# Normalising for sixteen LayerNorms: from VectorE to ScalarE, in a two-layer gated transformer on one Trainium2 core

## Chip, cores and metric

The kernel runs on one core of a Trainium2 chip. The metric is the device time of one execution in microseconds (us). TensorE (PE in the profile) multiplies, VectorE (DVE), ScalarE (ACT) and GpSimd (POOL) do the rest, and SyncE (SP) and ScalarE issue DMA transfers. Each engine works through its own program in order; semaphores order the engines against each other.

## What is computed

The input is four batches of 512 tokens of width 256, with a context of the same shape. Four gated blocks follow, each on a LayerNorm of what stands before it:

```python
def _layernorm(x, axis=-1, eps=1e-05):
    m = jnp.mean(x, axis=axis, keepdims=True)
    v = jnp.var(x, axis=axis, keepdims=True)
    return (x - m) / jnp.sqrt(v + eps)

x = x + tanh(g_xattn[0]) * one_head_causal_cross_attention(_layernorm(x), ctx, ...)
x = x + tanh(g_ffn[0])   * linear_on_fp6_block_grid(_layernorm(x), weight, bias)
x = x + tanh(g_xattn[1]) * cross_attention_16_heads(_layernorm(x), ctx, ...)
x = x + tanh(g_ffn[1])   * two_layers_local_attention_and_gated_mlp(_layernorm(x), ...)
```

## The kernel before

The work has two halves. The first (phase A, up to about 604 us) computes the first three blocks for the four batches and the LayerNorm ahead of the fourth block; the second (phase B) runs the two local-attention layers. The change is in the first half alone.

A batch is held as four tiles of 128 tokens (TT = 4) by 256 columns. The core of the first half is the stream of the 16-head attention: 64 steps per batch. In a step, TensorE makes one 128x512 block of scores (`x_s`, line 1699), VectorE takes the maximum of each row (line 1309), and 23 steps behind, TensorE makes the transposed scores with the maximum already taken off (`x_st`, line 1719), ScalarE takes the exponential (line 992), and every fourth step TensorE multiplies by the values (line 1732). Scores and transposed scores have two PSUM banks each, so `x_s` of one step waits for the maximum two steps earlier, and `x_st` for the exponential two steps earlier. Where a batch's heads end, the next batch's follow.

Between the steps of batch b stands, piece by piece, the preparation of batch b+1 and the finishing of batch b-1. One list of steps, `sequence_a()`, gives the order for all engines; `chain()` (lines 76 to 90) lists the pieces and `SLOTS` (line 47) says behind which stream step each one stands. Every engine runs the handlers that it has for the listed steps, in that order. The opening prepares batch 0 with no stream beside it.

Each batch has four LayerNorms, named here by their steps:

- s0 (`("s", "norm", c, 0)`, slot 1): of the input, for the first block.
- s1 (`("s", "norm", c, 1)`, slot 27): for the fp6 linear. Its consumers: VectorE's block maxima and scales (`s_scale`, slot 28, lines 1171 to 1175) and GpSimd's bias addition (line 782).
- p (`("p", "xn", c)`, slot 49): for the 16-head attention's queries. Consumers: TensorE's transposes (`p_xt`, slots 51 and 52), GpSimd's bias addition (line 809).
- y (`("x", "yn", b)`, slot 38): for the second half, stored to DRAM by SyncE.

In each, VectorE takes the statistics (`layer_stats`, lines 1141 to 1149: four `bn_stats`, four `bn_aggr`), GpSimd adds the epsilon and raises to the power -1/2 (`reciprocal_root`, lines 760 to 763), and VectorE normalises with four instructions (line 1153). The step for the statistics stands before the step for the normalising in the list, with stream steps between them. In the second half the LayerNorm is already normalised on ScalarE (`f_hn`, line 1091), with a negated mean from VectorE (line 1500) and a product from GpSimd (line 859).

Of the kernel before, what the change touches and what calls it, by code (L numbers as in the profile page):

```python
# [22 lines left out]
ACT = mybir.ActivationFunctionType  # L23
# [4 lines left out]
TT = SEQ // P  # L28
# [217 lines left out]
def build(nc, io, phases="ABC"):  # L246
    with ExitStack() as ctx:
# [155 lines left out]
        s_meanvar = signal("s_meanvar", 2)  # L403
        s_vareps = signal("s_vareps", 2)
        s_rstd = signal("s_rstd", 2)
# [23 lines left out]
        p_meanvar = signal("p_meanvar", 1)  # L429
        p_vareps = signal("p_vareps", 1)  # L430
        p_rstd = signal("p_rstd", 1)
# [5 lines left out]
        y_meanvar = signal("y_meanvar", 1)  # L437
        y_vareps = signal("y_vareps", 1)
        y_rstd = signal("y_rstd", 1)
# [301 lines left out]
        def _(pool):  # L741
# [22 lines left out]

            if "A" in phases:
# [8 lines left out]
                def s_ln(it, n):  # L774
                    pool.wait_ge(s_meanvar.sem, s_meanvar.at(it, n + 1))
                    reciprocal_root(s_vareps, s_rstd, it, n + 1, meanvar[:, :, 1], vareps[:], rstd[:])
                    if n == 1:

                        pool.wait_ge(s_xn.sem, s_xn.at(it, 2))
                        if it == 0:  # L780
                            pool.wait_ge(seed_q.sem, 10)
                        pool.tensor_tensor(x1b[:], x1[:], fbias[:].unsqueeze(1).to_broadcast([P, TT, DIM]),
                                           ALU.add).then_inc(x1b_done.sem, 1)
# [15 lines left out]
                def p_ln(it):  # L799
                    pool.wait_ge(p_meanvar.sem, p_meanvar.at(it, 1))  # L800
                    reciprocal_root(p_vareps, p_rstd, it, 1, meanvar1[:, :, 1], vareps1[:], rstd1[:])
# [15 lines left out]
                def x_yln(it):  # L817
                    pool.wait_ge(y_meanvar.sem, y_meanvar.at(it, 1))
                    reciprocal_root(y_vareps, y_rstd, it, 1, meanvar1[:, :, 1], vareps1[:], rstd1[:])
# [61 lines left out]
        def _(act):  # L881
# [10 lines left out]
            if "A" in phases:  # L892
# [41 lines left out]
                def p_ln(it):  # L934

                    if it + 1 < BATCH:
                        act.wait_ge(x2_done.sem, x2_done.at(it, 2))
                        act.wait_ge(s_psum.sem, s_psum.at(it, 2))
                        load_batch(it + 1)

# [120 lines left out]
                def z_v(it, t):  # L1061
                    if t == 0:
                        for g in range(XG):
# [9 lines left out]
                             ("p", "vp"): p_vp, ("x", "nt"): x_nt, ("x", "st"): x_st, ("x", "pv"): x_pv}  # L1073
# [61 lines left out]
        def _(dve):  # L1135
# [14 lines left out]

            def normalize(out, src, mv, rs, done):
                for t in range(TT):
                    last = dve.tensor_scalar(out[:, t, :], src[:, t, :], mv[:, t, 0:1], rs[:, t:t + 1], ALU.subtract, ALU.mult)
                last.then_inc(done.sem, 1)

            if "A" in phases:
# [80 lines left out]
                def s_norm(it, n):  # L1237
                    dve.wait_ge(s_rstd.sem, s_rstd.at(it, n + 1))
                    normalize(xn, x1 if n else xb, meanvar, rstd, s_xn)

# [44 lines left out]

                def p_xn(it):
                    dve.wait_ge(p_rstd.sem, p_rstd.at(it, 1))
                    normalize(xn1, x2, meanvar1, rstd1, p_xn_done)
# [48 lines left out]

                def x_yn(it):
                    dve.wait_ge(y_rstd.sem, y_rstd.at(it, 1))
                    normalize(x2b[it % 2], x3, meanvar1, rstd1, y_done)  # L1340
# [110 lines left out]
                def z_yt(it, j):  # L1451
                    turn_lo(it, j)
                    if j == 0:
                        for part in hT:
# [6 lines left out]
                handlers |= {("s", "ln"): s_ln, ("s", "s"): s_s, ("s", "pt"): s_pt, ("s", "o"): s_o, ("s", "norm"): s_norm, ("s", "scale"): s_scale, ("s", "grid"): s_grid,  # L1461
                             ("s", "ff"): s_ff, ("p", "ln"): p_ln, ("p", "xn"): p_xn, ("p", "xt"): p_xt, ("x", "co"): x_co,
                             ("p", "kp"): lambda it, m: x_proj(it, m, kpT, m), ("p", "qp"): lambda it, m: x_proj(it, 2 + m, qpT, m),
                             ("x", "s"): x_s, ("x", "nt"): x_nt, ("x", "ot"): x_ot, ("x", "op"): x_op,
                             ("x", "yln"): x_yln, ("x", "yn"): x_yn}
# [621 lines left out]
```

## Time and profile before

| | us |
|---|---|
| median of 3 runs | 1319.89 (1307.41 to 1322.60) |
| the profiled execution | 1313.99 |
| its span, first to last instruction | 1312.2 |
| busy: TensorE | 1091.4 (83%) |
| busy: VectorE | 836.4 (64%) |
| busy: ScalarE | 627.4 (48%) |
| busy: GpSimd | 457.3 (35%) |

The shares are means over stages with different limits. In the rows below, a timeline row gives the start and the duration in us, the engine, the line of the kernel, the operation with its output and inputs (buffer numbers left out), partitions x elements, the count, and in brackets how long the engine was idle before and what ended the wait. A row of several instructions ("x4") gives the time from the first start to the last end. A row by stretch gives the stretch, its length, the busy us and instructions of TensorE, its weight loads, VectorE, ScalarE and GpSimd, then TensorE's granted clock as a share of 2.4 GHz, the DMA share and GB/s. A row by line gives busy us and mean ns, then the idle time before.

### The profile page before, as it was taken

What the parts mean: (1) busy time and instruction counts of PE and PEld (TensorE: products, weight loads), DVE (VectorE), ACT (ScalarE), POOL (GpSimd) and SP (SyncE); (2) the same over time, 40 slices, a digit from 0 to 9 for tenths busy, and PEclk for the clock granted to TensorE, in tenths of its full rate; (3) what the DMA queues carried; (4) which work ended last, traced back from release to release, by engine and by line L of the source; (5) the groups of instructions that cost most, each with busy time, mean ns of one, the idle gap of its engine ahead of it and who ended that gap; (6) DMA issues with size and microseconds to landing.
All of it is one profiled execution on the core that took longest, in us unless ns stands there. A gap on an engine that the chain in (4) does not pass through costs nothing.

```text
span 1312.2 us, 19023 instructions
## 1 busy us (share of the span) xinstructions
PE 1091.4 (83%) x6614; PEld 784.9 (60%) x6618; DVE 836.4 (64%) x2160; ACT 627.4 (48%) x1353; POOL 457.3 (35%) x355
## 2 busy tenths in 40 slices
PE   5558889898888788887879889898898898898967
PEld 4436445444453343566668677686686686686756
DVE  4636786777776757436756658569538659558533
ACT  3212455455445346634643744645635635637521
POOL 3320320220121310313733735527515527528412
PEclk8867799889997898787889999899898999999979
DMA  4022113123115120021000000200110100100000
GB/s 124 13 59 47 26 45 50 41 62 61 25 45 120 17 56 33 1 81 41 32 1 16 33 1 16 81 19 15 46 65 16 49 1 16 48 16 33 1 33 16
DMA packets 25959, 49.38 MB, mean 38 GB/s; under 512 B 6289, under 2 KB 17041, under 8 KB 25873
## 3 DMA queue, kind: packets, MB, share of 16 engines
q1 hardware_dynamic: 18960, 39.88, 11.8%
q10 hardware_dynamic: 6912, 8.39, 1.9%
q8 instruction: 49, 0.80, 0.2%
q14 instruction: 38, 0.30, 0.1%
HBM read 27.02 MB, written 8.39 MB: 27 GB/s over the span
## 4 chain that ended last, share of the span: by engine, by line
PE 55%; DVE 16%; ACT 12%; POOL 7%; issue 5%; SPq 1%; DMA 1%; POOLq 0%; ACTq 0%; DVEq 0%
PE bank L1561 10%; PE bank L1562 9%; PE bank L1563 9%; PE bank L1810 5%; PE bank L1575 5%; PE bank L1732 4%; PE bank L1699 4%; DVE nmax L1309 3%; PE bank L1800 3%; POOL rnorm L825 2%; PE bank L1792 2%; ACT prob L1044 2%; SPq L621 1%; PE bank L1652 1%; ACT L1044 1%
## 5 line engine op out<-in xcount | busy, mean ns | idle before, releaser
L992 ACT ACTIVATE p<-bank 128x512 f32<-128x512 f32 x256 | 146.1, 594 | 106.4 <-PE bank L1719 104.5
L1309 DVE TENSOR_REDUCE nmax<-bank 128x1 f32<-128x512 f32 x256 | 167.9, 682 | 42.9 <-PE bank L1699 42.2
L843 POOL TENSOR_TENSOR prob<-prob,erec 128x512 f32<-128x512 f32 (+1 forms) x128 | 120.8, 946 | 156.6 <-DVE erec L1429 154.5
L825 POOL TENSOR_TENSOR rnorm<-sumsq_f,half_neg 128x16 f32<-128x16 f32 x32 | 92.9, 2902 | 230.4 <-DVE sumsq_f L1381 230.4
L1699 PE MATMUL bank<-kstack,qstack 48*128 48x512 f32 x256 | 122.5, 525 | 54.4 <-DVE nmax L1309 38.7
L1699 PEld LDWEIGHTS bank<-kstack,qstack 48*128 48x128 f32 x256 | 47.4, 201 | 142.2 <-DVE nmax L1309 92.7
L1719 PE MATMUL bank<-qstack,kstack 50*128 50x512 f32 x256 | 123.9, 525 | 0.6 <-ACT p L992 0.6
L761 POOL TENSOR_TENSOR vareps<-meanvar,ln_eps 128x4 f32<-128x4 f32 x16 | 3.2, 200 | 286.4 <-DVE meanvar L1148 286.3
L1800 PE MATMUL bank<-identx,prob 128*128 128x128 f32 x448 | 67.8, 290 | 36.4 <-ACT probT L2028 21.6
L1561 PE MATMUL bank<-wqkv_hi,hT_hi 128*128 128x512 f32 x192 | 82.2, 428 | 12.2 <-DVE hT_lo L1139 6.9
L1561 PE MATMUL bank<-fT_hi,w_hi 128*128 128x512 f32 x192 | 86.4, 450 | 5.1 <-DVE gelu L1515 3.4
L1800 PEld LDWEIGHTS bank<-identx,prob 128*128 128x128 f32 x448 | 50.0, 145 | 59.9 <-issue 43.4
L1562 PE MATMUL bank<-fT_lo,w_hi 128*128 128x512 f32 x192 | 79.8, 415 | 0.0
L1732 PE MATMUL bank<-p,v 128*32 128x512 f32 x512 | 79.5, 697 | 0.0
L1563 PE MATMUL bank<-fT_hi,w_lo 128*128 128x512 f32 x192 | 79.3, 413 | 0.0
L1562 PE MATMUL bank<-wqkv_lo,hT_hi 128*128 128x512 f32 x192 | 79.3, 413 | 0.0
L1563 PE MATMUL bank<-wqkv_hi,hT_lo 128*128 128x512 f32 x192 | 79.0, 412 | 0.0
L869 POOL TENSOR_TENSOR hidT_lo<-gelu,hidT_hi 128x512 fp32r<-128x512 f32 x48 | 61.5, 1281 | 47.8 <-DVE hidT_hi L1518 47.8
L1044 ACT ACTIVATE prob<-roped,nmax 128x256 f32<-128x256 f32 (+1 forms) x128 | 60.2, 472 | 34.1 <-DVE nmax L1421 33.9
L1792 PE MATMUL bank<-kT,qT 64*128 64x256 f32 (+1 forms) x512 | 68.2, 382 | 9.6 <-DVE rotated L1386 6.8
L1022 ACT ACTIVATE squares<-bank 128x1024 f32<-128x1024 f32 x32 | 32.8, 1026 | 85.9 <-PE bank L1563 85.9
L1044 ACT ACTIVATE prob<-rotated,nmax 128x256 f32<-128x256 f32 (+1 forms) x128 | 60.3, 473 | 25.2 <-DVE nmax L1421 23.1
(261 smaller groups left out, 2907.8 us busy)
## 6 DMA issues: line engine op xcount, KB each, us to landing
kstack<-kpT_hi SPq DMA_DIRECT2D x64, 64.0 KB, 2.3
qstack<-qpT_hi SPq DMA_DIRECT2D x64, 64.0 KB, 2.3
y_in<-stream SPq DMA_DIRECT2D x8, 512.0 KB, 4.5
r<-stream SPq DMA_DIRECT2D x8, 512.0 KB, 3.2
wqkv_raw<-in_wqkv SPq DMA_DIRECT2D x2, 1536.0 KB, 8.1
w_raw<-in_w SPq DMA_DIRECT2D x2, 1536.0 KB, 6.3
xb<-in_x ACTq DMA_DIRECT2D x4, 512.0 KB, 4.1
cb<-in_ctx ACTq DMA_DIRECT2D x4, 512.0 KB, 5.1
```

The lines of the kernel that those rows point to most:

```text
L825: pool.tensor_tensor(rnorm[:], sumsq_f[:], half_neg[:], ALU.pow).then_inc(rnorm_done.sem, 1)
L843: pool.tensor_tensor(prob[:, c, :, lo:], prob[:, c, :, lo:], erec[:, n, :].unsqueeze(2).to_broadcast([P, 2, 2 * P - lo]), ALU.mult).then_i ...
L992: act.activation(p1[:, n % XRING, (k % XG) * SEQ:(k % XG + 1) * SEQ], bank[:, 5 + k % 2, :], ACT.Exp).then_inc(p1_done.sem, 1)
L1044: last = act.activation(prob[:, c, i, lo:], masked[c][:, i, lo:], ACT.Exp, bias=nmax[:, n, i:i + 1], scale=-1.0, accum_out=esum[:, n, i:i ...
L1309: dve.tensor_reduce(nmax1[:, qt, col:col + 1], bank[:, 3 + i % 2, :], X_AXIS, ALU.max, negate=True).then_inc(nmax1_done.sem, 1)
L1561: pe.matmul(out, lh, rh, start=start and k == 0, stop=False)
L1562: pe.matmul(out, lh, rl, start=False, stop=False)
L1563: last = pe.matmul(out, ll, rh, start=False, stop=stop and k == n - 1)
L1699: pe.matmul(bank[:, 3 + i % 2, :], qstack[rows, g, jj, tile_of(qt)], kstack[rows, g, jj, :], start=True, stop=True).then_inc(s1_psum.sem, 1)
L1719: pe.matmul(bank[:, 5 + k % 2, :], kstack[rows, g, jj, tile_of(kt)], qstack[rows, g, jj, :], start=True, stop=True).then_inc(s1T_psum.sem, 1)
L1732: last = pe.matmul(bank[32 * j:32 * j + XV, 2, :], v1[:, it % 2, kt, 8 * (j // 2) + 2 * g + j % 2, :], p1[:, (XH * it + n) % XRING, j * SE ...
L1800: last = pe.transpose(bank[:, first_bank + c % 2, tile_of(2 * i + k)], prob[:, c, i, tile_of(k)], ident)
```

## The change

VectorE no longer normalises in the first half. After the aggregation it waits for its own means, negates them in place (one instruction on 128x4), and goes on. GpSimd, after the power, waits for the negated means and multiplies them by the root, into the tile that held the variance plus epsilon. ScalarE, at the place of the normalising step in its own list, waits for both and runs four activations (Identity) with that product as bias and the root as scale. The semaphores count two events where they counted one. The order of the steps is the same. GpSimd's additions, TensorE's transposes, VectorE's block scales and SyncE's store wait for the same semaphores as before, now raised by ScalarE.

```diff
@@ signals
-        s_meanvar = signal("s_meanvar", 2)
+        s_meanvar = signal("s_meanvar", 4)
-        s_rstd = signal("s_rstd", 2)
+        s_rstd = signal("s_rstd", 4)
...
-        p_meanvar = signal("p_meanvar", 1)
+        p_meanvar = signal("p_meanvar", 2)
-        p_rstd = signal("p_rstd", 1)
+        p_rstd = signal("p_rstd", 2)
...
-        y_meanvar = signal("y_meanvar", 1)
+        y_meanvar = signal("y_meanvar", 2)
-        y_rstd = signal("y_rstd", 1)
+        y_rstd = signal("y_rstd", 2)
@@ GpSimd
+            def scale_and_shift(meanvar_done, vareps_done, rstd_done, it, n, mv, tmp, out):
+
+                pool.wait_ge(meanvar_done.sem, meanvar_done.at(it, 2 * n + 1))
+                reciprocal_root(vareps_done, rstd_done, it, n + 1, mv[:, :, 1], tmp, out)
+                pool.wait_ge(meanvar_done.sem, meanvar_done.at(it, 2 * n + 2))
+                pool.wait_ge(rstd_done.sem, rstd_done.at(it, 2 * n + 1))
+                pool.tensor_tensor(tmp, mv[:, :, 0], out, ALU.mult).then_inc(rstd_done.sem, 1)
...
                 def s_ln(it, n):
-                    pool.wait_ge(s_meanvar.sem, s_meanvar.at(it, n + 1))
-                    reciprocal_root(s_vareps, s_rstd, it, n + 1, meanvar[:, :, 1], vareps[:], rstd[:])
+                    scale_and_shift(s_meanvar, s_vareps, s_rstd, it, n, meanvar, vareps[:], rstd[:])
...
                 def p_ln(it):
-                    pool.wait_ge(p_meanvar.sem, p_meanvar.at(it, 1))
-                    reciprocal_root(p_vareps, p_rstd, it, 1, meanvar1[:, :, 1], vareps1[:], rstd1[:])
+                    scale_and_shift(p_meanvar, p_vareps, p_rstd, it, 0, meanvar1, vareps1[:], rstd1[:])
...
                 def x_yln(it):
-                    pool.wait_ge(y_meanvar.sem, y_meanvar.at(it, 1))
-                    reciprocal_root(y_vareps, y_rstd, it, 1, meanvar1[:, :, 1], vareps1[:], rstd1[:])
+                    scale_and_shift(y_meanvar, y_vareps, y_rstd, it, 0, meanvar1, vareps1[:], rstd1[:])
@@ ScalarE
+                def normalize(out, src, nm, rs, done):
+                    for t in range(TT):
+                        last = act.activation(out[:, t, :], src[:, t, :], ACT.Identity, bias=nm[:, t:t + 1], scale=rs[:, t:t + 1])
+                    last.then_inc(done.sem, 1)
+
+                def s_norm(it, n):
+                    act.wait_ge(s_rstd.sem, s_rstd.at(it, 2 * n + 2))
+                    normalize(xn, x1 if n else xb, vareps, rstd, s_xn)
+
+                def p_xn(it):
+                    act.wait_ge(p_rstd.sem, p_rstd.at(it, 2))
+                    normalize(xn1, x2, vareps1, rstd1, p_xn_done)
+
+                def x_yn(it):
+                    act.wait_ge(y_rstd.sem, y_rstd.at(it, 2))
+                    normalize(x2b[it % 2], x3, vareps1, rstd1, y_done)
...
+                             ("s", "norm"): s_norm, ("p", "xn"): p_xn, ("x", "yn"): x_yn}
@@ VectorE
                     last = dve.bn_aggr(mv[:, t, :], st[:, t, :])
                 last.then_inc(meanvar_done.sem, 1)
-
-            def normalize(out, src, mv, rs, done):
-                for t in range(TT):
-                    last = dve.tensor_scalar(out[:, t, :], src[:, t, :], mv[:, t, 0:1], rs[:, t:t + 1], ALU.subtract, ALU.mult)
-                last.then_inc(done.sem, 1)
+                dve.wait_ge(meanvar_done.sem, meanvar_done.at(it, 2 * n - 1))
+                dve.tensor_scalar(mv[:, :, 0], mv[:, :, 0], -1.0, None, ALU.mult).then_inc(meanvar_done.sem, 1)
...
-                def s_norm(it, n):
-                    dve.wait_ge(s_rstd.sem, s_rstd.at(it, n + 1))
-                    normalize(xn, x1 if n else xb, meanvar, rstd, s_xn)
...
-                def p_xn(it):
-                    dve.wait_ge(p_rstd.sem, p_rstd.at(it, 1))
-                    normalize(xn1, x2, meanvar1, rstd1, p_xn_done)
...
-                def x_yn(it):
-                    dve.wait_ge(y_rstd.sem, y_rstd.at(it, 1))
-                    normalize(x2b[it % 2], x3, meanvar1, rstd1, y_done)
```

## Rows read from the trace of the kernel before

**Rows 1.** Busy us by stage, 197 to 305 us: length, engines, clock, DMA, GB/s.

```profile
197.00:305.00 108.00, 96.22 (x521) 51.57 (x518) 80.33 (x171) 55.43 (x104) 18.59 (x16) 0.90 0.24 50
```

**Rows 2.** The same view of line 1153 alone (VectorE), 94 to 600 us.

```profile
94.00:600.00 506.00, 16.49 (x48) 0.86 0.21 47
```

**Rows 3.** Timeline, second half: start us, us, engine, line, operation, count, idle.

```profile
612.12 2.90 POOL L825 TENSOR_TENSOR rnorm<-sumsq_f,half_neg 128x16 f32<-128x16 f32 x1 [22.08 <-DVE sumsq_f L1381]
...
614.11 0.17 DVE L1500 TENSOR_SCALAR nmean<-fmeanvar 128x8 f32<-128x8 f32 x1
...
615.55 1.64 POOL L763 TENSOR_TENSOR frstd<-fvareps,half_neg 128x8 f32<-128x8 f32 x1
...
617.33 0.20 POOL L859 TENSOR_TENSOR nmr<-nmean,frstd 128x8 f32<-128x8 f32 x1
...
617.57 3.19 ACT L1091 ACTIVATE hn<-r,nmr,frstd 128x128 f32<-128x128 f32 x8 [2.04 <-POOL nmr L859]
```

**Rows 4.** Groups by line, ScalarE's copies of line 956 at two widths.

```profile
L956 ACT ACTIVATE p0T<-bank 128x256 f32<-128x256 f32 x4 | 1.5, 384 | 4.1 <-PE bank L1575 3.9
...
L956 ACT ACTIVATE p0T<-bank 128x128 f32<-128x128 f32 x4 | 1.1, 282 | 1.1 <-PE bank L1575 1.1
```

**Rows 5.** The timeline at s1 of batch 2.

```profile
240.02 1.01 POOL L763 TENSOR_TENSOR rstd<-vareps,half_neg 128x4 f32<-128x4 f32 x1
...
241.06 1.38 DVE L1153 TENSOR_SCALAR xn<-x,meanvar,rstd 128x256 f32<-128x256 f32 x4 [0.20 <-POOL rstd L763]
...
242.52 2.36 POOL L782 TENSOR_TENSOR xb<-x,fbias 128x1024 f32<-128x1024 f32 x1 [1.50 <-DVE xn L1153]
...
244.20 0.72 DVE L1173 TENSOR_SCALAR qscale<-absmax 128x32 f32<-128x32 f32 x1
...
245.91 0.79 PE L1699 MATMUL bank<-kstack,qstack 48*128 48x512 f32 x1 [0.97 <-DVE nmax L1309]
```

**Rows 6.** The timeline at p of batch 1.

```profile
174.68 1.02 POOL L763 TENSOR_TENSOR rstd<-vareps,half_neg 128x4 f32<-128x4 f32 x1
...
175.61 1.11 ACT L992 ACTIVATE p<-bank 128x512 f32<-128x512 f32 x2 [0.82 <-PE bank L1719]
176.01 1.36 DVE L1153 TENSOR_SCALAR xn<-x,meanvar,rstd 128x256 f32<-128x256 f32 x4
...
177.43 0.66 PE L1575 MATMUL bank<-identx,xn 128*128 128x128 f32 x4 [1.38 <-DVE xn L1153]
...
183.32 0.43 DVE L1301 CAST qpT_hi<-proj 128x512 fp32r<-128x512 f32 x1 [1.49 <-ACT proj L970]
```

**Rows 7.** The timeline at y of batch 0.

```profile
265.85 0.59 ACT L992 ACTIVATE p<-bank 128x512 f32<-128x512 f32 x1
...
266.99 0.49 PE L1719 MATMUL bank<-qstack,kstack 50*128 50x512 f32 x1
```

**Rows 8.** The timeline at s0 of batch 3.

```profile
309.54 0.50 PE L1699 MATMUL bank<-kstack,qstack 48*128 48x512 f32 x1 [0.24 <-DVE nmax L1309]
```

**Rows 9.** The timeline at p of batch 0 (the opening).

```profile
76.59 1.38 DVE L1153 TENSOR_SCALAR xn<-x,meanvar,rstd 128x256 f32<-128x256 f32 x4 [1.41 <-POOL rstd L763]
...
78.03 1.97 PE L1575 MATMUL bank<-identx,xn 128*128 128x128 f32 x8 [5.50 <-DVE xn L1153]
```

**Rows 10.** The timeline at y of batch 3, where the second half begins.

```profile
599.02 1.07 ACT L884 ACTIVATE hT_hi<-bank 128x512 fp32r<-128x512 f32 x2
...
602.66 1.29 DVE L1139 TENSOR_TENSOR hT_lo<-bank,hT_hi 128x512 fp32r<-128x512 f32 x2
...
604.01 0.79 PE L1561 MATMUL bank<-wqkv_hi,hT_hi 128*128 128x512 f32 x1 [6.86 <-DVE hT_lo L1139]
```

**Rows 11.** The timeline at p of batch 2.

```profile
281.10 1.36 DVE L1153 TENSOR_SCALAR xn<-x,meanvar,rstd 128x256 f32<-128x256 f32 x4
...
291.50 0.43 DVE L1301 CAST qpT_hi<-proj 128x512 fp32r<-128x512 f32 x1 [2.06 <-ACT proj L970]
```

**Rows 12.** The busy time by stretch there.

```profile
282.00:286.00 4.00, 3.51 (x14) 2.00 (x12) 2.95 (x6) 2.52 (x5) 2.36 (x1) 0.50 0.03 8
```

More of the change, by code:

```diff
@@ L1072, in _ @@
                              ("p", "qp"): lambda it, m: x_proj(it, 2 + m, m, m, bq4[:, m:m + 1], XD ** -0.5),
-                             ("p", "vp"): p_vp, ("x", "nt"): x_nt, ("x", "st"): x_st, ("x", "pv"): x_pv}
+                             ("p", "vp"): p_vp, ("x", "nt"): x_nt, ("x", "st"): x_st, ("x", "pv"): x_pv,
+                             ("s", "norm"): s_norm, ("p", "xn"): p_xn, ("x", "yn"): x_yn}
                 handlers |= {("z", "wqkv"): lambda it, i: split_weight("wqkv", 0, (i,)), ("z", "wo_w"): lambda it, i: split_weight("wo", 0, (i,)),
@@ L1460, in _ @@
                              ("w", "q4"): w_dequant, ("w", "bias"): w_bias, ("w", "ff"): w_ff}
-                handlers |= {("s", "ln"): s_ln, ("s", "s"): s_s, ("s", "pt"): s_pt, ("s", "o"): s_o, ("s", "norm"): s_norm, ("s", "scale"): s_scale, ("s", "grid"): s_grid,
-                             ("s", "ff"): s_ff, ("p", "ln"): p_ln, ("p", "xn"): p_xn, ("p", "xt"): p_xt, ("x", "co"): x_co,
+                handlers |= {("s", "ln"): s_ln, ("s", "s"): s_s, ("s", "pt"): s_pt, ("s", "o"): s_o, ("s", "scale"): s_scale, ("s", "grid"): s_grid,
+                             ("s", "ff"): s_ff, ("p", "ln"): p_ln, ("p", "xt"): p_xt, ("x", "co"): x_co,
                              ("p", "kp"): lambda it, m: x_proj(it, m, kpT, m), ("p", "qp"): lambda it, m: x_proj(it, 2 + m, qpT, m),
                              ("x", "s"): x_s, ("x", "nt"): x_nt, ("x", "ot"): x_ot, ("x", "op"): x_op,
-                             ("x", "yln"): x_yln, ("x", "yn"): x_yn}
+                             ("x", "yln"): x_yln}
                 handlers |= {("z", "wqkv"): lambda it, i: split_weight("wqkv", 0, (i,)), ("z", "wo_w"): lambda it, i: split_weight("wo", 0, (i,)),
```

## The prediction

> **What bounds the kernel now.** I read the page first, then the busy time by stage, then the chain of waits, then the timeline at each LayerNorm. The change touches only the first half (0 to about 604 us). A steady batch of the stream is the stretch from 197 to 305 us: TensorE is busy 96.2 of 108 us, VectorE 80.3, ScalarE 55.4, at a mean granted clock of 0.90 [rows 1]. So TensorE is nearly full, VectorE is the second, and ScalarE has half its time free. That suggests a gain: the 64 normalising instructions come off VectorE, 48 of them inside the stream, where they take 16.5 us [rows 2]. But all engines work in order and hand each other two small PSUM buffers, so what counts is not busy time but who waits for the normalised tile, and what stands behind it in the queue that now makes it. I go through the sixteen LayerNorms (four kinds, s0, s1, p, y, in four batches) by place.
>
> **Prices.** The second half already normalises in the new way, so its rows give most prices. There the power ends at 615.55 + 1.64 = 617.19, the small GpSimd product runs from 617.33 for 0.20, and ScalarE begins at 617.57: 0.38 us from the root to ScalarE [rows 3]. Today VectorE begins 0.03 us after the root (240.02 + 1.01 = 241.03, then 241.06) [rows 5]. The start moves by +0.35.
>
> Eight ScalarE instructions of 128 columns take 3.19 us, 0.40 each [rows 3]. The new ones have 256 columns; a copy grows from 282 to 384 ns between these widths, so +0.10 [rows 4]. Four times 0.50 is 2.0 us, against 1.38 for VectorE's four [rows 5]: +0.62. Bounds: 1.6 us if more columns cost nothing, 2.4 if they cost twice as much. So **a LayerNorm whose consumer waits gets 0.35 + 0.62 = 1.0 us longer.**
>
> VectorE loses 1.38 us and gains the negation of four means, 0.17 us by the row with eight [rows 3], some 0.2 with its wait: 1.2 us less per LayerNorm. Behind it in VectorE's queue stand the stream's maxima. On GpSimd the product stands ahead of the bias additions of s1 and p, which wait for the normalised tile anyway. Bounds of the negation: nothing, if it hides in the gap after the aggregation, to 1.2 us, if it had to wait until GpSimd's power is through. I take 0.2: in the second half the same negation ran in 0.17 us at 614.11 while GpSimd's longer power was running from 612.12 to 615.02 [rows 3]. The Trainium skill (SBUF — State Buffer, "Who interferes with whom") has a rule that would speak against the change: VectorE's tensor-scalar form on SBUF can need the port pair that it shares with GpSimd, and the later of the two is then blocked for the whole of the other's instruction. The trace agrees for one case, the block scale that ends at 244.92 as GpSimd's addition ends at 244.88 [rows 5], but not for the power in [rows 3]. By the rule the negation would cost up to 1.2 us each, which is the fifth case below.
>
> **Opening, two on the chain (s1, p of batch 0): +2.0.** No stream runs yet and everything is serial: VectorE waits 1.41 us for the root, normalises 76.59 to 77.97, and TensorE, idle for 5.50 us, begins at 78.03 [rows 9]. The full 1.0 shows; the same chain stands at 49.6. The first s0, ahead of them, I put at 0: ScalarE reaches it after the conversions that VectorE waits for too (bound 0.6 either way).
>
> **s0 of batches 1 to 3: -0.5.** Its consumer comes several stream steps later, and the root is long ready. What VectorE's 1.4 us cost is the 0.24 us that TensorE waited for the maximum at 309.54 [rows 8]; I count it twice (batches 2 and 3) and nothing for batch 1. ScalarE's gap covers the 2.0 us. Without that cover exponentials would be late, up to 2 us.
>
> **s1 of batches 1 to 3: +3.0.** VectorE normalises 241.06 to 242.44. Behind it: GpSimd's bias addition from 242.52 for 2.36 us, the block scale, which ends with that addition at 244.92, the reciprocal, one maximum, and then TensorE at 245.91, having waited 0.97 us for it [rows 5]. Nothing in this line is shortened, and its start comes 1.0 us later. The maximum that VectorE now takes while ScalarE normalises comes sooner, but the next stands behind the block scale. ScalarE's exponentials behind the wait are late as well, within the same gap.
>
> **p of batches 1 to 3: +2.1.** Here the root is ready before VectorE is: 174.68 + 1.02 = 175.70. ScalarE would begin at 175.70 + 0.38 = 176.08 and end at 178.1, against VectorE's 177.37 [rows 6]: +0.7. TensorE's transposes wait for just this (1.38 us idle at 177.43) [rows 6]. The two exponentials that now run at 175.61 come behind it, in time for the matmuls after the transposes.
>
> **y of batches 0 and 1: +3.0.** The result only goes to DRAM (SyncE's store waits for it, and moves with it). But on ScalarE it stands behind the copies of the values and ahead of the exponential that now starts at 265.85 [rows 7]. With 2.0 us between them that exponential starts at 267.85 and ends at 268.44. The score matmul two steps on, now at 266.99, needs its bank and cannot start before 268.45: +1.5 us for TensorE and all behind it. VectorE's earlier maximum does not help: its next step waits for ScalarE's copy, also behind the normalising.
>
> **y of batches 2 and 3: 0 and -1.1.** In batch 2 both engines have room (bound 0.6). The last one is a gain: VectorE normalises in front of the first transposed tile of the second half, and TensorE waits 6.86 us, until 604.01, for that tile [rows 10]. Afterwards ScalarE normalises from 599.0 to 601.0, makes the high parts (1.07 us) by 602.1, VectorE follows with the second low part by 602.8: 1.1 us sooner.
>
> **Sum:** 2.0 - 0.5 + 3.0 + 2.1 + 3.0 + 0 - 1.1 = +8.5 us. The profiled execution took 1313.99 us (span 1312.2), so 1322.5, say **1323 us**. That is a little above the median of the three runs (1319.89), themselves 15 us apart, so the change may drown in them; 2%, some 26 us, is about what a measurement of this kernel can tell from no change.
>
> **Rivals.**
> *VectorE was the bound (faster).* If ScalarE's gaps swallow the normalising, each of the twelve in the stream gives back 1.2 us: 14 us less, 1300. For it: VectorE is 74% busy, and TensorE's waits on the stream's scores end with its maxima [rows 1, 5, 8]. Against it: at s1 and p the next step waits for the normalised tile itself.
> *It is swallowed (no change).* Delays run into the next wait and vanish, and the opening and the last y cancel: 1314 to 1317. For it: ScalarE has 52 us free per batch [rows 1].
> *The clock falls (slower).* A longer wait of TensorE may let its granted clock drop for the next step. Price: from p's normalising to the first query projection it takes 176.01 to 183.32, 7.3 us, in batch 1, but 281.10 to 291.50, 10.4 us, in batch 2, where the granted clock was 0.50, the 1.2 GHz level, from 282 to 286 [rows 6, 11, 12]. A fall costs 3.1 us. At five places still at the full level (p of batches 1 and 3, y of 0 and 1, s1 of batch 3) that is +15.5, thus 1338. To be slower by over 2% it takes (26.4 - 8.5)/3.1, about six falls.
> *The change does not relieve VectorE.* If the negation always waits for GpSimd's power, VectorE gets back what it lost: 16 times 1.0 more than I count, 1338 too.
>
> **How the numbers follow.** Forecast 0.50 (own range 1317 to 1331, from 1.6 and 2.4 us per normalising, 0.4 us over thirteen places, and half the y delay); swallowed 0.20; VectorE the bound 0.12; clock 0.13; negation 0.05. The range takes in most of the third and the lower part of the last two: 1306 to 1338. Even all of VectorE's gain is 1.1%, so faster by over 2% has 0.02; slower by over 2% needs the clock or the negation beyond their price: 0.07; within 2%: 0.91.
>
> **What would show it.** VectorE's busy time falls by about 19 us and ScalarE's rises by some 32 us (64 times 0.50). At s1 the time from the root to the first maximum behind the block scale grows by 1.0 us; at p TensorE's wait for the transposes now ends with ScalarE, 0.7 us later; at y of batches 0 and 1 a score matmul waits for an exponential; the second half starts 1.1 us nearer to the last batch's end. The steady batch lengthens by about 3 us. I am wrong if those waits are no longer, if the negation lasts over 0.3 us, if a table load appears between normalising and exponentials, or if the second half changes in length.

## The result, and the profile after

The change makes the kernel slower by about one per cent. Four runs of the changed kernel took 1330.85 to 1334.47 us, median 1333.51; four of the kernel before beside them took 1307.41 to 1322.60, median 1319.94. The ratio is 1.0129 with a 95% interval of 1.0087 to 1.0170: 17 us of 1316, between 11.5 and 22.4. The two medians by themselves are 13.6 us apart, inside that interval. The forecast was 1323 us in a range of 1306 to 1338, an increase of 8.5 us. The time is in the range and the sign is right, but the size is half of what was measured. The profiled execution took 1330.85 us with a span of 1329.1, 16.9 us more than before.

The page of the changed kernel, its span and busy time:

```profile
span 1329.1 us, 19075 instructions
PE 1105.4 (83%) x6618; PEld 791.6 (60%) x6618; DVE 820.2 (62%) x2112; ACT 657.5 (49%) x1417; POOL 461.0 (35%) x371
```

VectorE loses 16.2 us and ScalarE gains 30.1, near the 19 and 32 that were expected. The same kernel, groups by line from 0 to 604 us: ScalarE's normalising and VectorE's negation (busy us, mean ns of one, idle time before; four more instructions of the last y run from 614 us on):

```profile
L948 ACT ACTIVATE xn<-x,vareps,rstd 128x256 f32<-128x256 f32 x32 | 16.6, 588 | 30.4 <-POOL vareps L771 30.4
...
L948 ACT ACTIVATE xn<-xb,vareps,rstd 128x256 f32<-128x256 f32 x16 | 8.3, 588 | 0.0
L948 ACT ACTIVATE x2b<-x,vareps,rstd 128x256 f32<-128x256 f32 x12 | 6.2, 589 | 0.0
...
L1174 DVE TENSOR_SCALAR meanvar<-meanvar 128x4 f32<-128x4 f32 x16 | 2.7, 170 | 0.5
```

The sixteen negations take 0.17 us each. The timeline of the changed kernel at the places of the forecast, in order of time: the opening's p (78 us), p of batch 1 (178 to 183), s1 of batch 2 (247 to 255), y of batch 0 (274 to 277) and the start of the second half (618):

```profile
78.43 1.97 PE L1583 MATMUL bank<-identx,xn 128*128 128x128 f32 x8 [6.53 <-ACT xn L948]
...
178.89 1.02 POOL L763 TENSOR_TENSOR rstd<-vareps,half_neg 128x4 f32<-128x4 f32 x1
180.41 0.20 POOL L771 TENSOR_TENSOR vareps<-meanvar,rstd 128x4 f32<-128x4 f32 x1 [0.50 <-POOL rstd L763]
180.65 2.07 ACT L948 ACTIVATE xn<-x,vareps,rstd 128x256 f32<-128x256 f32 x4 [1.65 <-POOL vareps L771]
182.77 1.12 PE L1583 MATMUL bank<-identx,xn 128*128 128x128 f32 x4 [2.29 <-ACT xn L948]
...
247.59 1.01 POOL L763 TENSOR_TENSOR rstd<-vareps,half_neg 128x4 f32<-128x4 f32 x1
248.74 0.20 POOL L771 TENSOR_TENSOR vareps<-meanvar,rstd 128x4 f32<-128x4 f32 x1
248.98 2.08 ACT L948 ACTIVATE xn<-x,vareps,rstd 128x256 f32<-128x256 f32 x4 [3.08 <-POOL vareps L771]
251.13 2.36 POOL L789 TENSOR_TENSOR xb<-x,fbias 128x1024 f32<-128x1024 f32 x1 [2.19 <-ACT xn L948]
252.34 1.19 DVE L1193 TENSOR_SCALAR qscale<-absmax 128x32 f32<-128x32 f32 x1
...
274.14 2.06 ACT L948 ACTIVATE x2b<-x,vareps,rstd 128x256 f32<-128x256 f32 x4
276.11 0.58 ACT L1014 ACTIVATE p<-bank 128x512 f32<-128x512 f32 x1
276.74 0.53 PE L1727 MATMUL bank<-qstack,kstack 50*128 50x512 f32 x1 [1.43 <-ACT p L1014]
277.20 1.93 PE L1740 MATMUL bank<-p,v 128*32 128x512 f32 x8
...
618.04 0.79 PE L1569 MATMUL bank<-wqkv_hi,hT_hi 128*128 128x512 f32 x1 [5.97 <-DVE hT_lo L1162]
```

Read against the rows of before, nearly every wait that the forecast named is there. At the opening's p, TensorE waits 6.53 us where it waited 5.50 [rows 9]: +1.03. At p of batch 1 it waits 2.29 instead of 1.38 [rows 6]: +0.9, of which 0.36 is a product of GpSimd that is late there once. At s1 the block scale ends 4.93 us after the root (253.53 against 248.60) where it took 3.89 [rows 5]: +1.04. At y of batch 0, TensorE waits 1.43 us for an exponential that stands behind the normalising; the forecast said 1.5. At the second half's start it waits 5.97 instead of 6.86 [rows 10]: 0.9 back.

The steady batch of before [rows 1] has this counterpart in the changed kernel, from 3.8 us behind the first maximum of batch 1 to 3.8 us behind that of batch 2 in both (length; busy TensorE, weight loads, VectorE, ScalarE, GpSimd; granted clock, DMA share, GB/s):

```profile
205.00:318.50 113.50, 98.95 (x518) 53.41 (x518) 76.31 (x159) 62.99 (x120) 19.41 (x20) 0.88 0.23 48
```

The stretch is 5.5 us longer where 3 were expected. VectorE has 4.0 us less to do, and TensorE is busy for 2.7 us more with the same matmuls at a granted clock of 0.88 instead of 0.90. So the waits are as forecast, and yet the increase is twice as much. The experiments go after that.

### The profile page after: what moved, and what is told of

Its sections match the earlier page's. It is cut to its first block, busy times and chain, and to the rows that moved or that the text cites. A ratio compares the mean times of both kernels' runs of the same rounds, so it can differ in the third digit from the quotient of the medians.

```text
span 1329.1 us, 19075 instructions
## 1 busy us (share of the span) xinstructions
PE 1105.4 (83%) x6618; PEld 791.6 (60%) x6618; DVE 820.2 (62%) x2112; ACT 657.5 (49%) x1417; POOL 461.0 (35%) x371
## 4 chain that ended last, share of the span: by engine, by line
PE 56%; ACT 14%; DVE 14%; POOL 7%; issue 5%; SPq 1%; DMA 1%; POOLq 0%; ACTq 0%; DVEq 0%
PE bank L1569 11%; PE bank L1570 9%; PE bank L1571 9%; PE bank L1583 5%; PE bank L1818 4%; PE bank L1707 4%; PE bank L1740 4%; PE bank L1808 3%; DVE nmax L1321 2%; POOL rnorm L830 2%; ACT prob L1066 2%; PE bank L1800 2%; SPq L621 1%; PE bank L1660 1%; ACT L1066 1%
## 5 line engine op out<-in xcount | busy, mean ns | idle before, releaser
L1707 PE MATMUL bank<-kstack,qstack 48*128 48x512 f32 x256 | 125.7, 542 | 52.4 <-DVE nmax L1321 36.5
L1569 PE MATMUL bank<-wqkv_hi,hT_hi 128*128 128x512 f32 x192 | 82.0, 427 | 11.6 <-DVE hT_lo L1162 6.0
```

The costliest lines, as they stand in the source:

```text
L1569: pe.matmul(out, lh, rh, start=start and k == 0, stop=False)
L1707: pe.matmul(bank[:, 3 + i % 2, :], qstack[rows, g, jj, tile_of(qt)], kstack[rows, g, jj, :], start=True, stop=True).then_inc(s1_psum.sem, 1)
```

## The experiments

Every run is compared with runs of the kernel before on the same chip (e1 to e4 on one, e5 to e12 on another). That kernel alone spreads from 1304 to 1330 us, so an interval of a ratio is some 0.35% (4.6 us) to either side. Microseconds below are the ratio less one, times 1316, the median of before in these runs. The last column is the granted clock of TensorE over the whole execution, as a mean of the runs.

| run | what it is | ratio to before | 95% interval | us | clock |
|---|---|---|---|---|---|
| (the change) | all four kinds on ScalarE | 1.0129 | 1.0087 to 1.0170 | +17.0 | 0.892 |
| e1 | s0 alone | 1.0011 | 0.9977 to 1.0046 | +1.4 | 0.897 |
| e2 | s1 alone | 1.0029 | 0.9993 to 1.0064 | +3.8 | 0.898 |
| e3 | p alone | 1.0055 | 1.0022 to 1.0088 | +7.2 | 0.900 |
| e4 | y alone | 1.0080 | 1.0044 to 1.0115 | +10.5 | 0.890 |
| e5 | y alone, later in ScalarE's list | 1.0029 | 0.9996 to 1.0062 | +3.8 | 0.895 |
| e6 | the change, y later | 1.0054 | 1.0023 to 1.0085 | +7.1 | 0.898 |
| e7 | the change, fill at p | 1.0032 | 1.0003 to 1.0061 | +4.2 | 0.904 |
| e8 | before, fill at p | 0.9923 | 0.9885 to 0.9961 | -10.1 | 0.903 |
| e9 | the change, y later and fill | 1.0039 | 1.0003 to 1.0075 | +5.1 | 0.900 |
| e10 | e9, VectorE kept loaded | 1.0016 | 0.9984 to 1.0048 | +2.1 | 0.905 |
| e11 | s0 and later y alone, fill | 0.9961 | 0.9925 to 0.9997 | -5.1 | 0.903 |
| e12 | before, fill at p and in the opening | 0.9975 | 0.9941 to 1.0009 | -3.3 | 0.901 |

The kernel before has a mean clock of 0.899. From run to run of it, time goes with this clock: a straight line through 93 of its runs gives 8.2 us more for a clock lower by 0.01, with a scatter of 2.2 us about the line. By this line, as an estimate, the lower clock of the changed kernel is worth 5.5 us of its 17.0, and that of y alone 7.0 of its 10.5. The line is a correlation, and not good to better than some 5 us for another kernel: e8 lies 5.3 us below it.

### One kind at a time

The first four runs split the change. Each engine asks a set for its kind, and what is not in the set stays as it was, without negation and product:

```diff
+MOVED = {("y", b) for b in range(4)}        # e1: "s0", e2: "s1", e3: "p", e4: "y"
...
 def x_yn(it):                               # ScalarE; the other kinds alike
+    if ("y", it) not in MOVED:
+        return
     act.wait_ge(y_rstd.sem, y_rstd.at(it, 2))
     normalize(x2b[it % 2], x3, vareps1, rstd1, y_done)
...
 def x_yn(it):                               # VectorE
+    if ("y", it) in MOVED:
+        return
     dve.wait_ge(y_rstd.sem, y_rstd.at(it, 1))
     normalize(x2b[it % 2], x3, meanvar1, rstd1, y_done)
```

s0 alone:

> Only the four s0 LayerNorms are normalised on ScalarE (with negation and product); s1, p and y stay on VectorE as before. Waits theory (the forecast's step): s0's consumer comes several steps later, so -0.5 us, between -1 and +1. VectorE-was-the-bound rival: three stream places give 1.2 us each, -3.6. Clock rival: no TensorE wait is lengthened here, so no stretch at the full granted clock falls, 0.

Measured +1.4 us (-3.0 to +6.1): the forecast's -0.5 is inside; the gain of 3.6 of the rival in which VectorE was the bound is just outside.

s1 alone:

> Only the four s1 LayerNorms are on ScalarE. Waits theory: 1.0 us each, three in the stream and one in the opening, so +4.0; at each the time from the end of the root to the next block scale grows by 1.0 us. If the delays were swallowed by later waits: 0. Clock rival: one more fall of 3.1 us at batch 3, thus +7.

Measured +3.8 us (-0.9 to +8.4), with +4.0 expected.

p alone:

> Only the four p LayerNorms are on ScalarE. Waits theory: +0.7 in each stream batch and +1.0 in the opening, +3.1 in all, and the way from the normalising to the first query projection in batch 1 stays near 7.3 us plus 0.7. Clock theory (formed from the trace of the changed kernel, where that way took 10.4 us in batch 1 and the granted clock was 0.50): the longer wait of TensorE takes its clock away in batches 1 and 3, 2.5 to 3.1 us each, so +8 to +9 in all. If the change in the clock there came from elsewhere (another kind's delay, or chance), batch 1 has the granted clock of the kernel before at this place.

Measured +7.2 us (2.9 to 11.6). The +3.1 of the waits is just inside, and the +8 to +9 of the clock as well, so the time does not decide. The granted clock of the profiles is the next thing to look at. Busy time in the 8 us that begin with p's transposes of batch 1 (the last three figures are granted clock, DMA share, GB/s), for the kernel before:

```profile
177.00:185.00 8.00, 7.57 (x40) 4.13 (x40) 5.68 (x11) 4.27 (x8) 3.55 (x2) 1.00 0.01 2
```

for the changed kernel:

```profile
183.00:191.00 8.00, 8.00 (x32) 3.75 (x32) 3.26 (x5) 4.33 (x9) 2.15 (x1) 0.67 0.00 1
```

for p alone:

```profile
183.00:191.00 8.00, 8.00 (x27) 3.98 (x28) 3.27 (x5) 3.87 (x7) 2.36 (x1) 0.50 0.01 1
```

and for s1 alone:

```profile
182.00:190.00 8.00, 7.91 (x26) 3.98 (x27) 4.50 (x8) 3.58 (x7) 2.37 (x1) 0.50 0.01 2
```

The clock fell at p in both kernels in which p was moved. But it also fell in the last one, where p is still VectorE's. So the fall is not a mark of p's move; this place loses its clock easily, and the profiled execution of before happened to keep it in batch 1 while losing it in batch 2 [rows 12]. The profiles of all runs without work in that wait say the same, and a little more: in the 8 us behind p's normalising, 1.00 was granted at 5 of 15 places where p is VectorE's (before, e1, e2, e4, e5; batches 1 to 3), and at none of 9 where it is ScalarE's (the change, e3, e6). Against it stands the mean clock of all twelve runs of p alone, 0.900, which is not below that of before. That the clock made p's +7.2 is thus not shown.

y alone:

> Only the four y LayerNorms are on ScalarE. Waits theory: the exponential behind the normalising is late, +1.5 us for batches 0 and 1, nothing for batch 2, and 1.1 us back at the last one: +1.9. If the last one gives back less, as the trace of the changed kernel suggests (some 0.5): +2.5. Swallowed: -1.1 to 0. Clock rival: a fall of 3.1 us at one or both of batches 0 and 1: +5 to +8.

Measured +10.5 us (5.8 to 15.1): the forecast's +1.9 is well outside. This is the term that was wrong. Its mean clock, 0.890, is the lowest of all kernels here. The timeline of y alone at batch 0:

```profile
267.74 2.06 ACT L969 ACTIVATE x2b<-x,vareps,rstd 128x256 f32<-128x256 f32 x4
...
269.70 0.58 ACT L1041 ACTIVATE p<-bank 128x512 f32<-128x512 f32 x1
...
270.33 0.79 PE L1779 MATMUL bank<-qstack,kstack 50*128 50x512 f32 x1 [1.42 <-ACT p L1041]
...
271.05 1.93 PE L1792 MATMUL bank<-p,v 128*32 128x512 f32 x8
...
281.31 0.28 PE L1623 MATMUL bank<-wff_hi,xT_lo 128*128 128x256 f32 x1
```

The exponential follows the normalising, and TensorE's score matmul two steps on waits 1.42 us for it, as the forecast had it. But then the product with the values takes 1.93 us, where before it took 1.07, and from the score matmul's start to the end of the feed-forward matmuls it is 281.59 - 270.33 = 11.3 us. In the kernel before the same stretch goes from 266.99 [rows 7] to the end of this row, 274.51, which is 7.5 us:

```profile
274.23 0.28 PE L1563 MATMUL bank<-wff_hi,xT_lo 128*128 128x256 f32 x1
```

The 3.7 us of difference come after the wait. (This profile is of the fastest of the twelve runs of e4, 1314.02 us where their median is 1327.37; it shows what a fall looks like, not what the usual run lost.) The busy time of y alone in the 8 us behind it has a granted clock of 0.52, nearly all at the 1.2 GHz level:

```profile
270.00:278.00 8.00, 7.67 (x28) 3.82 (x29) 4.96 (x9) 4.63 (x9) 0.00 (x0) 0.52 0.18 69
```

The kernel before has 1.00 at the same place, and the changed kernel 0.79 (both in 8 us behind the matmul that waits):

```profile
266.00:274.00 8.00, 7.03 (x51) 4.45 (x49) 6.64 (x13) 4.79 (x9) 0.00 (x0) 1.00 0.37 98
```

```profile
277.00:285.00 8.00, 7.40 (x43) 4.36 (x43) 5.64 (x10) 4.02 (x8) 0.00 (x0) 0.79 0.16 66
```

The wait is the same wherever y stands ahead of these exponentials, and the clock behind it is not. These are the six such places of the profiles, with the time from the start of the score matmul that waits to the end of the feed-forward matmuls, where before takes 7.5 (batch 0) and 7.6 us (batch 1):

```
e4, y alone:   batch 0  wait 1.42, then 11.3 us   batch 1  wait 1.43, then 8.8 us
the change:    batch 0  wait 1.43, then  8.9 us   batch 1  wait 1.42, then 7.5 us
e7, with fill: batch 0  wait 1.42, then  7.5 us   batch 1  wait 1.43, then 8.6 us
```

At the 22 other places of this kind (y on VectorE, or later in ScalarE's list) the granted clock is 1.00 over the same matmuls. So the clock fell at four of six places behind this wait, at none of 22 without it, and cost 1.2 us a place on average beside the 1.4 of the wait.

### The order in ScalarE's list

If y costs because it stands ahead of exponentials, a later place must mend it. ScalarE alone runs y of batches 0 and 1 behind the feed-forward step; GpSimd and VectorE wait until the tiles that y shares with p are free:

```diff
-                run_all(SEQ_A, handlers)
+                late = list(SEQ_A)                                   # ScalarE only
+                for c in (2, 3):
+                    late.remove(("x", "yn", c - 2))
+                    late.insert(late.index(("s", "ff", c, 1)) + 1, ("x", "yn", c - 2))
+                run_all(late, handlers)
...
 def p_ln(it):                                                        # GpSimd
+    if it >= 2:
+        pool.wait_ge(y_done.sem, y_done.at(it - 2, 1))
...
     dve.wait_ge(x2_done.sem, x2_done.at(it, 2))                      # VectorE, p_ln
+    if it >= 2:
+        dve.wait_ge(y_rstd.sem, y_rstd.at(it - 2, 2))
```

With y alone on ScalarE:

> Only the four y LayerNorms are on ScalarE, as in the run that moves y alone, but in ScalarE's own list the normalising of batches 0 and 1 stands six stream steps later, behind the feed-forward matmuls' step, where ScalarE was idle for 2.76 us before. Order theory: y cost time because the exponentials stood behind 2.06 us of normalising (TensorE waited 1.42 us for one at 270.33). Without that the two waits of 1.4 us go: 3 us below y alone. If the granted clock that fell at 270.3 there fell because of this wait, the fall goes too and y alone comes to the kernel before within 2 us. If the order has nothing to do with it, the time stays that of y alone, 10 us above before.

With the whole change:

> The changed kernel with the same later place for y of batches 0 and 1 in ScalarE's list. Order theory: 3 us below the changed kernel (1333.5), about 1330.5; with the clock that falls behind these waits, 6 below, 1327. Not the order: no change.

The first went from +10.5 to +3.8, the second from +17.0 to +7.1. The two steps are 6.7 us (0 to 13) and 9.9 us (3 to 17), with the half-widths of both intervals added in squares. By the middle values both are two to three times the 3 us of the waits, as the theory had it in which the clock falls behind them, though 3 us lie within both intervals. By the middle values, the place of y was worth more than half of the change's cost. The mean clock went with it: from 0.890 to 0.895 in y alone and from 0.892 to 0.898 in the whole change, where the rise is worth 4.5 us by the line above. In e5 the exponential is no longer behind the normalising, which follows in ScalarE's gap; the granted clock there is 1.00. The timeline and the busy time of e5 at y of batch 0:

```profile
263.12 0.59 ACT L1043 ACTIVATE p<-bank 128x512 f32<-128x512 f32 x1
263.64 0.60 ACT L912 ACTIVATE xT_hi<-bank 128x512 fp32r<-128x512 f32 x1
...
268.95 2.07 ACT L971 ACTIVATE x2b<-x,vareps,rstd 128x256 f32<-128x256 f32 x4
```

```profile
263.00:271.00 8.00, 7.42 (x54) 4.98 (x53) 6.41 (x11) 6.90 (x14) 0.00 (x0) 1.00 0.21 35
```

### Work for TensorE in the wait at p

The rival of the clock says that a longer wait at p takes the clock away. To try it, TensorE transposes a constant in that wait, into a PSUM bank that p's own transposes write over:

```diff
 def p_xt(it, j):                                  # TensorE
+    if j == 0 and it >= 1:
+        pe.wait_ge(x2_done.sem, x2_done.at(it, 1))
+        for n in range(16):                       # 10 in the kernel before
+            turn(0, [ident])
     pe.wait_ge(p_xn_done.sem, p_xn_done.at(it, 1))
```

In the changed kernel:

> The changed kernel with sixteen more 128x128 transposes on TensorE (into a PSUM bank that is written over next) in the wait for p's normalised tile, batches 1 to 3. They take some 1.85 us (eight take 1.12 in a row of the trace), the waits are 2.29, 1.93 and 1.94 us, so by themselves they cost nothing. If the granted clock falls behind p because TensorE waits there, it stays at 1.00 behind p of batches 1 and 3 and 5 to 6 us come back: about 1328. If the falls have another cause, or come from the waits ahead of p, nothing comes back: 1333 to 1335.

In the kernel before:

> The kernel before with ten such transposes (1.2 us at the full clock) in TensorE's wait for p's normalised tile, batches 1 to 3, where it is 1.38, 0.49 and 1.38 us. If the waits at p make the clock fall, the fall behind p of batch 2 (granted 0.50 from 282 to 286) goes, 2 to 3 us less, minus 0.7 of the fill: 2 us below before. If they do not: 1 to 2 us above it.

The fill gives 12.8 us back in the changed kernel (6 to 19), and 10.1 in the kernel before (5 to 15), both more than was expected (5 to 6, and 2). The mean clock rose to 0.904 and 0.903, worth 9.4 and 3.2 us by the line above; the rest of the gain in the kernel before is not explained. Busy time of e7 in the 8 us behind p of batch 1, and the same of e8:

```profile
184.00:192.00 8.00, 7.81 (x44) 3.66 (x42) 5.44 (x10) 5.43 (x11) 3.26 (x3) 1.00 0.01 2
```

```profile
182.00:190.00 8.00, 8.00 (x44) 3.70 (x44) 5.33 (x10) 5.39 (x10) 3.25 (x3) 1.00 0.01 3
```

Two things follow. The wait at p does cost clock: with work in it, 1.00 is granted behind p where the changed kernel had 0.67, and so (once 0.99) at all 18 such places of the six kernels with a fill. And much of that cost is there without the change. The time from the root to the first query projection on VectorE shows both, in batches 1, 2 and 3 (us):

```
p on VectorE:           before 7.6 10.7 7.6, e1 9.2 10.7 7.6, e2 11.5 7.6 10.7, e4 9.2 9.2 9.1, e5 7.6 10.6 10.5
p on ScalarE:           the change 11.2 12.3 11.4, e3 12.3 9.9 9.9, e6 11.7 12.3 11.4
p on VectorE, filled:   e8 7.6 7.6 7.6, e12 7.6 7.6 7.6, e11 7.6 7.6 8.5
p on ScalarE, filled:   e7 8.8 8.4 8.4, e9 8.7 8.4 8.4, e10 8.7 8.4 8.4
```

With the clock kept, p on ScalarE is 0.8 us longer, about the 0.7 of the forecast. Without the fill the means are 9.3 and 11.4: the change makes 2.1 us a place in these profiles, 0.8 by the wait and some 1.3 by more falls of the clock. By the time, filled against filled, the change makes 14.3 us against e8 (8 to 21) and 7.5 against e12 (2 to 13), the kernel before with this fill and one in the opening, where it makes 17.0 without; so how much of the 17.0 are falls at p is not settled by the runs. The kernel before with the fill is faster than both kernels of this case, by 0.8% and 2.0%.

### Both edits, and VectorE's relief

With y later and the fill together:

> The changed kernel with both edits: y of batches 0 and 1 later in ScalarE's list, and sixteen transposes in TensorE's wait for p's tile. If the two add, ratio 1.0129 - 0.0075 - 0.0097 = 0.996 of the kernel before, about 1311. Against the kernel before with the same fill (0.9923) what is left is the forecast's steps without y of batches 0 and 1: 2.0 - 0.5 + 3.0 + 2.1 - 1.1 = +5.5 us, thus 1310. If the rest of the excess is elsewhere (s1, or the opening), it stays 10 us or more above the kernel before with the fill.

Measured +5.1 us, not -5: by the middle values the two edits do not add, by 10.8 us (2 to 20; the sum rests on the +17.0 of the change, from four runs). Rows of e7 at y of batch 0 suggest a reason. There y stands at its old place and TensorE waits the same 1.42 us, but the product with the values behind it takes 1.06 us, as at the full clock:

```profile
278.76 0.50 PE L1731 MATMUL bank<-qstack,kstack 50*128 50x512 f32 x1 [1.42 <-ACT p L1014]
279.19 1.06 PE L1744 MATMUL bank<-p,v 128*32 128x512 f32 x8
```

With the clock kept at y of batch 0, moving y could only save the wait itself. But in batch 1 of the same profile the clock falls behind the same wait:

```profile
386.83 0.49 PE L1731 MATMUL bank<-qstack,kstack 50*128 50x512 f32 x1 [1.43 <-ACT p L1014]
387.25 1.64 PE L1744 MATMUL bank<-p,v 128*32 128x512 f32 x8
```

So the fill does not keep the clock at y, and why the edits do not add stays open. Against e8, e9 is 15.3 us slower (8 to 22), where the forecast's remaining terms make 5.5; against e12 it is 8.4 slower (2 to 15). Against e11, which has the same later y and a fill but s1 and p on VectorE, it is 10.3 slower (4 to 17), where the terms of s1 and p with the opening make 3.0 + 2.1 + 2.0 = 7.1.

The same kernel with VectorE kept loaded:

> The run above with VectorE kept as busy as before the change: at the place of each old normalising step it reads 224 columns of a constant four times (about 1.2 us) into an unused tile. If the relief of VectorE gives anything back (the rival in which VectorE was the bound: 1.2 us at each of twelve places in the stream), this is 10 to 14 us slower than the run above. If VectorE is not what the stream waits for, within 3 us of it.

```diff
+def busy(*_):                                     # VectorE, at ("s", "norm"), ("p", "xn"), ("x", "yn")
+    for t in range(TT):
+        n = next(spare)
+        dve.tensor_reduce(unused[:, n:n + 1], identx[:, 0:224], X_AXIS, ALU.max)
```

It comes out 3.0 us faster than e9 (from 9 faster to 3 slower), so the 10 to 14 us slower of the rival are excluded. The stream of batch 1, e9 and then e10:

```profile
197.10:308.80 111.70, 101.48 (x536) 56.06 (x537) 76.28 (x160) 62.97 (x121) 19.31 (x21) 0.87 0.23 48
```

```profile
199.50:309.00 109.50, 98.74 (x537) 54.89 (x536) 80.84 (x177) 62.71 (x121) 19.50 (x21) 0.89 0.24 49
```

VectorE is 4.6 us busier in the second, about as busy as before the change [rows 1], and the batch is not longer.

### Versions that could be faster

What no consumer waits for, with the fill: `MOVED` holds s0 and y, y stands later, and p's wait has ten transposes.

> A version that keeps from the change only what no consumer waits for: s0 and y on ScalarE (y of batches 0 and 1 at the later place), s1 and p on VectorE, and ten transposes in p's wait. By the forecast's terms -0.5 and -1.1: 1.6 us below the kernel before with the same fill (0.9923, 1304.3), about 1303. If VectorE's relief at these eight places pays 1.2 us each: 1297. If y still costs, as y at the later place alone suggests (ratio 1.0029): 1308.

Measured -5.1 us (-9.9 to -0.4): faster than before, and no faster than e8. s0 and y on ScalarE bring nothing measurable, and the 1308 us of the case in which y still costs something is nearest to it. Last, the fill of e8 also in the opening:

```diff
-    if j == 0 and it >= 1:
+    if j == 0:
...
-        for n in range(10):
+        for n in range(10 if it else 20):
```

> The kernel before with ten transposes in TensorE's wait for p's tile in batches 1 to 3, and twenty in the wait of 5.50 us for p's tile of batch 0, in the opening, where the granted clock is 0.50 for much of the time. If work of TensorE in a wait brings the clock back there too: 2 to 5 us below the same kernel without the opening's fill (0.9923), about 1301. If the opening's clock does not hang on this wait: the same, 1304.

Measured -3.3 us (-7.8 to +1.2): the opening's fill brings nothing that can be seen. It even came out 6.8 us slower than e8 (0 to 14), which neither case had; together the two say how far the fill's gain in the kernel before is known: 3 to 10 us.

## Why the prediction was right and wrong

**Prices: right.** ScalarE begins 0.38 us after the root at seven of the sixteen places, as at s1 of batch 2 (248.60 to 248.98); at p of batch 1 it is 0.74, and at the others ScalarE itself comes later. Its four instructions take 2.06 to 2.08 us where 2.0 was taken, and a negation 0.17 us where 0.2 was.

**The negation waits for GpSimd: it did not.** At p of batch 1 the aggregation ends at 178.53 and the negation runs from 178.56 to 178.73; GpSimd adds the epsilon beside it from 178.61, and its power starts at 178.89. In all sixteen places the negation starts before either and is through 0.15 us or more before the power, so the case of the forecast, a negation that meets the power, did not occur. The rule of the Trainium skill (SBUF — State Buffer, "Who interferes with whom") that the forecast weighed is thus not tested by the negation. The trace agrees with it elsewhere: the block scale of s1, which runs beside GpSimd's bias addition from 251.13 to 253.49, takes 1.19 us and ends at 253.53, where before it took 0.72 and also ended with that addition [rows 5].

**s0: not told apart.** -0.5 was forecast and +1.4 measured (-3.0 to +6.1).

**s1: right.** +1.04 at the row of batch 2; alone +3.8 with 4.0 forecast (but the interval, -0.9 to +8.4, holds zero too). One reading of the forecast's clock rival does not hold: it counts s1 of batch 3 among the places still at the full level, but in the kernel before 0.59 was granted in the 8 us from 353, behind that place, already.

**p: the wait is right, the time is uncertain.** TensorE's wait grew from 1.38 to 2.29 in batch 1, with 0.36 of it from a product that was late once. With the clock kept by a fill p is 0.8 longer, so the +0.7 of the forecast stands for the wait. Alone p measured +7.2 with 3.1 forecast, at the edge of its interval. The profiles without a fill have 2.1 a place, by the clock; the mean clock of p alone does not.

**Opening: 2.0 or a little more.** TensorE's wait at p grew by 1.03 as forecast. The first maximum of the stream starts at 95.0 us before and 95.7 after, but the profiled execution of before was late. These are the starts in all the profiles (us):

```
s1 and p on VectorE:  before 95.0, e1 92.5, e4 92.6, e5 92.2, e8 93.1, e11 94.5 (e12 92.8, its opening filled)
one of them moved:    e2 95.9, e3 95.7
both moved:           after 95.7, e6 95.2, e7 97.2, e9 96.8, e10 98.0
```

The first and the last line have means of 93.3 (six, without e12) and 96.6: +3.3 rather than 2.0, with starts that spread over some 3 us in each line.

**y of batches 0 and 1: the step that failed, by its size.** The sum gave it 3.0, "+1.5 us for TensorE and all behind it", twice. The mechanism is the right one: the wait is 1.43 in batch 0 of the changed kernel and 1.42 in batch 1, and a later place takes it away. But the 3.0 counted the wait alone, and the time that hangs on this place measured 9.9 us in the changed kernel (3 to 17) and 6.7 with y alone (0 to 13). In the trace of y alone, the matmuls behind the wait of batch 0 ran at a granted clock of 0.52, and that came to 3.7 us beside the wait's 1.4; over the six places of this kind it came to 1.2. The lower mean clock of y alone, worth some 7 us by the line, and its rise when y is moved later say the same of all the runs. The forecast had this as a rival at 3.1 us a fall, with 0.13, beside the sum and not in it. It was no rival to the waits: it comes on top of them, at some of the places. The measured 1333.5 us lies above the forecast's own 1317 to 1331; the stated range holds it because the rivals had a part of it.

**y of batch 3: right.** 0.9 us back, 1.1 forecast.

**VectorE was the bound: it was not.** e10 gives VectorE the work back and nothing is lost. Its relief is worth at most 3 us here by the interval of e10 against e9, and so, beside the 0.9 us at the start of the second half, the change has only costs.

**It is swallowed: it was not.** The waits came through to the end.

**What stays open.** The waits in the trace come to about 2 + 3 + 3 + 3 - 1 = 10 us (opening, s1, p, y of batches 0 and 1, y of batch 3). Of the remaining 7 of the 17, the lower mean clock makes 5.5 by the line, an estimate. Where the clock was lost is shown for y, by the rows and by the later place. For p the profiles and the mean clock of p alone disagree, the same code has other granted clocks in other profiles, and e9 is not the sum of e6 and e7. The forecast's own range is also a little off its sum: 0.4 us over thirteen places and half the y delay give 1316 to 1329, not 1317 to 1331. Of the 16.9 us between the two profiles 2.6 are not the change's at all: from the start of the last normalising instruction of the second half to the end of the span, where nothing was edited, before takes 39.8 us and after 42.4.

## What to carry to other kernels

Moving work off an engine helps only if that engine is what the others wait for, however much time the new one has free; keep the old engine loaded in a trial, and see whether anything is lost. On an engine that works in order, look at what stands behind the moved work: two microseconds ahead of an exponential that TensorE needs cost, by the middle values, two to three times the wait that they made, and six steps later in the list they cost less. Where TensorE must wait at a place that loses its clock, a handful of matmuls into a bank that is written next may be worth more than a move of elementwise work.

## What was not expected of the hardware

A wait of TensorE of 1.42 us was followed by a granted clock of 0.52 in one kernel (e4, y of batch 0), and by matmuls at the full clock in another (e7, the same place) and at y of batch 1 of the changed kernel. So the wait alone does not decide. Nor does the fill at p of the batch before: e7 has it, and at y of batch 1, behind 1.43 us, only 0.79 was granted. What does decide was not found.

Transposes were enough to keep the clock: with sixteen of 128x128 fp32 in the wait, 1.00 was granted behind p. The Trainium skill (TensorE: Matmul & The Clock Gate, Part 4: PE-mode transpose) says that the full clock doesn't engage for transposes in TensorE's transpose mode. The measurement of e7 and e8 is otherwise for these fp32 transposes, which kept a clock that was already at 1.00, and it decides here.

GpSimd's small product started 0.14 us after the power at s1 of batch 2 (248.60 to 248.74) and 0.50 after it at p of batch 1, where a low part of 4x512 was on VectorE from 179.84 to 180.51. Once in these sixteen places a product of 0.20 us was late by 0.36. Whether VectorE's instruction held it was not tried.
